# Expert routing in pieces beside the tiles, four more images normed in the head

## The diff under test

- The head now norms images 0 to 5 and routes pairs 0 and 1. Before it normed images 0 and 1 and routed pair 0, and images 2 to 5 and pair 1 were dealt with beside the tiles of group 0.
- Images stay in three buffers and are normed in place; before there were two, and a third for the normed image. In the head the four turns of an image go to four PSUM banks, and not to one.
- The six weight pieces are loaded straight to where their low parts will stand, with no wait on each other. Before they were staged in three buffers that other tiles own.
- GpSimd scatters pair 0 in four portions, with the power for images 3, 4 and 5 between them.
- Beside the tiles every part of a norm or a routing has a step of its own, by the table `BESIDE`: the beginning of a norm, the normalising and the logits are split in two, the places in two, the tile table in four, the pads in four.
- The 16 dependent additions over a pair's blocks become one scan over 8 x 17 values with a mask; so do the 8 additions over experts.
- Blocks of group 0 begin at step 42 of group 1, two in every three steps; before at step 24, one in every two.

```diff
+ROUTE = (NGROUPS * E, max(MOST), max(GTILES), NGROUPS * max(GTILES), E * (PT + 1))
+XS = 3
...
-        x = st.sb("x", [P, 2, KC, N])
-        xn = st.sb("xn", [P, KC, N])
+        x = st.sb("x", [P, XS, KC, N])
...
+        BESIDE = (
+            {"shift": {1: 2}, "exp": {2: 2}, "choose0": {3: 2}, "choose1": {4: 2}, "choose2": {5: 2}, "choose3": {6: 2},
+             "choose4": {7: 2}, "prefix": {8: 2}, "place0": {9: 2}, "place1": {10: 2},
+             "turn": {1 + i: 16 + i for i in range(8)},
+             "tiles0": {12: 1}, "tiles1": {14: 1}, "tiles2": {16: 1}, "tiles3": {18: 1},
+             "pads0": {15: 1}, "pads1": {17: 1}, "pads2": {19: 1}, "pads3": {21: 1}},
+            {"begin0": {0: 6, 4: 7}, "begin1": {1: 6, 6: 7}, "means": {2: 6, 7: 7}, "spread": {3: 6, 8: 7}, "vars": {4: 6, 9: 7},
+             "eps": {5: 6, 10: 7}, "normal0": {7: 6, 12: 7}, "normal1": {9: 6, 13: 7}, "logits0": {11: 6, 15: 7},
+             "logits1": {12: 6, 16: 7}, "turn": {13 + i: 24 + i for i in range(8)},
+             "shift": {17: 3}, "exp": {18: 3}, "choose0": {19: 3}, "choose1": {20: 3}, "choose2": {21: 3}, "choose3": {22: 3},
+             "choose4": {23: 3}, "prefix": {24: 3}, "place0": {25: 3}, "place1": {26: 3},
+             "tiles0": {28: 2}, "tiles1": {30: 2}, "tiles2": {32: 2}, "tiles3": {34: 2},
+             "pads0": {31: 2}, "pads1": {33: 2}, "pads2": {35: 2}, "pads3": {37: 2}, "load_x": {29: 8, 36: 9, 38: 10}})
...
         def block_at(step):
-            for g in range(NGROUPS - 1):
-                at = FIRST_TILE[g + 1] + (24 if g == 0 else 5)
-                n, odd = divmod(step - at, 2 if g == 0 else 1)
-                if odd == 0 and 0 <= n < MOST[g]:
-                    return FIRST_BLOCK[g] + n
-            return None
+            for n in range(MOST[0]):
+                if step == FIRST_TILE[1] + 42 + 3 * n // 2:
+                    return n
+            n = step - FIRST_TILE[2] - 5
+            return FIRST_BLOCK[1] + n if 0 <= n < MOST[1] else None
```

GpSimd:

```diff
-                for g in range(NGROUPS):
-                    for step in range(last_part(g) + 1):
-                        parts(g, step)
+                for n in range(3):
+                    root(n)
+                scatter(0, range(0, 5))
+                root(3)
+                scatter(0, range(5, 10))
+                root(4)
+                scatter(0, range(10, 14))
+                root(5)
+                scatter(0, range(14, PT))
+                scatter(1, range(PT))
+                scatter(2, range(PT))
+                root(6)
+                root(7)
+                scatter(3, range(PT))
```

VectorE, the sum over blocks and the head:

```diff
-                    link(nc.vector.tensor_copy(before[:, 0, :], base[:, :]))
-                    for c in range(PT):
-                        link(tt(before[:, c + 1, :] if c + 1 < PT else base[:, :], before[:, c, :], total[:, c, :], ALU.add))
+                    link(nc.vector.tensor_copy(totals[:, :, 1:PT + 1], total))
+                    link(nc.vector.tensor_copy(totals[:, :, 0], starts[:, g, :] if 2 * p == FIRST_IMG[g] else base[:, :]))
+                    link(nc.vector.tensor_tensor_scan(before[:, :, :].rearrange("p e c -> p (e c)"), mask,
+                                                      totals[:, :, :].rearrange("p e c -> p (e c)"), 0.0, ALU.mult, ALU.add))
+                    link(nc.vector.tensor_copy(base[:, :], before[:, :, PT]))
...
-                for step in range(HEAD):
-                    parts(parts_at(0, step, NAMES))
-                    for j in pieces_at(step):
-                        piece(j)
+                for n in range(2):
+                    norm_head(n)
+                    for k in range(KC):
+                        normal(n, k)
+                norm_head(2)
+                piece(0)
+                for k in range(KC):
+                    normal(2, k)
+                piece(1)
+                shift(0)
+                piece(2)
...
+                choose_all(0)
+                place0(0)
+                place1(0)
+                tiles0(0)
+                tiles1(0)
+                tiles2(0)
+                tiles3(0)
+                norm_head(3)
+                piece(3)
+                piece(4)
+                for k in range(KC):
+                    normal(3, k)
+                norm_head(4)
+                piece(5)
+                shift(1)
+                for k in range(KC):
+                    normal(4, k)
+                norm_head(5)
+                choose_all(1)
+                place0(1)
+                place1(1)
+                for k in range(KC):
+                    normal(5, k)
```

PE's head:

```diff
-                for step in range(HEAD):
-                    parts(parts_at(0, step, NAMES))
+                for n in range(2):
+                    means(n)
+                    variances(n)
+                logits(0, ALL)
+                means(2)
+                variances(2)
+                logits(1, ALL)
+                for n in range(2):
+                    for q in range(4):
+                        turn(n, q)
                 pe.wait_ge(sem("loaded"), 16 * len(loads))
+                prefix(0)
+                logits(2, ALL)
+                for q in range(4):
+                    turn(2, q)
+                means(3)
+                variances(3)
+                logits(3, ALL)
+                for q in range(4):
+                    turn(3, q)
+                means(4)
+                variances(4)
+                logits(4, ALL)
+                means(5)
+                variances(5)
+                prefix(1)
+                logits(5, ALL)
+                pe.wait_ge(sem("rows_ready"), 16)
+                pe.wait_ge(sem("slots_ready"), 2)
```

More of the change, by code:

```diff
@@ L917, in build_expert_layer, with halves @@
         y_ps = lambda n: bank(4 + n % 2)
+        turn_bank = lambda n, q: bank(q if n < 4 else 6)
+        norm_bank = lambda n: head_norm if n < 6 else small
+        prefix_bank = lambda p: bank(4) if p < 2 else small
+        moments = lambda n: moments_of[:, n % 2]
+        def halves(j):
+            name, k = pieces[j]
+            if name == "w2":
+                return w2[:, k, :, 0:C], w2[:, k, :, C:2 * C]
+            return [w13[:, i, k, :, (0 if name == "w1" else C):][:, :, 0:C] for i in range(2)]
@@ L932, in parts_at @@
[L932 to L940, removed]
@@ L954, in build_expert_layer, with beside @@
+        def beside(n, names):
+            g = group_of(n)
+            if g == len(BESIDE):
+                return []
+            return [(name, BESIDE[g][name][n - FIRST_TILE[g]]) for name in names if n - FIRST_TILE[g] in BESIDE[g].get(name, {})]
         FIRST_BLOCK = [NT * m for m in FIRST_IMG]
@@ L1031, in _ @@
                     load_piece(j)
-                sp.wait_ge(sem("const"), 3)
-                for g in range(NGROUPS):
-                    for i in range(SPARE):
-                        first_row = FIRST_ROW[g] + E * ROOM[g] + i * P
-                        sp.dma_start(taken[first_row:first_row + P, :], zeros[:, :]).then_inc(sem("spared"), 16)
-                for step in range(HEAD):
-                    parts(parts_at(0, step, ("logits", "tiles")))
-                    for j in pieces_at(step):
-                        if j + 3 < len(pieces):
-                            load_piece(j + 3)
+                load_x(2)
+                for j in range(3, len(pieces)):
+                    load_piece(j)
+                load_x(3)
+                load_x(4)
+                sp.wait_ge(sem("const"), 3)
+                pads(0, range(E))
+                spare_rows(0)
+                load_x(5)
+                spare_rows(1)
+                load_x(6)
+                spare_rows(2)
                 sp.wait_ge(sem("spared"), 16 * NGROUPS * SPARE)
@@ L1049, in _ @@
                         store_tile(step - LATE)
+                    if step == 6:
+                        load_x(7)
                     if step < T:
-                        parts(parts_beside(step, ("logits", "tiles")))
+                        for name, n in beside(step, ("load_x", "pads0", "pads1", "pads2", "pads3")):
+                            if name == "load_x":
+                                load_x(n)
+                            else:
+                                q = int(name[-1])
+                                pads(n, (2 * q, 2 * q + 1))
                     n = block_at(step)
@@ L1054, in _ @@
                         store_half(n // 4 - 1)
-                        if n // 4 % NH == 0:
+                        if n // 4 % NH == 0 and n // NT >= 2:
                             load_x(B + n // NT + 1)
@@ L1060, in _ @@
                         load_x(B + n // NH + 2)
-                for m in range(2):
-                    sp.wait_ge(sem(f"stored{m}"), 16 * NH * (B // 2))
+                for i in range(XS):
+                    sp.wait_ge(sem(f"stored{i}"), 16 * NH * len([m for m in range(B) if (B + m) % XS == i]))
                 for n, count in stored_rows(NGROUPS - 1):
```

(97 more changed lines are left out.)

246 lines of the change are left out of this document (107 added, 139 removed).

## What the kernel has to compute

```python
x = x + _L1_conv_ref(_gn(x), gate_w, w1, w2, w3)

def _L1_conv_ref(hidden_states, gate_w, w1, w2, w3):
    x = jnp.transpose(hidden_states, (0, 2, 3, 1)).reshape(-1, c)
    probs = jax.nn.softmax((x @ gate_w.T).astype(jnp.float32), axis=-1)
    rw, sel = jax.lax.top_k(probs, 2)
    rw = rw / jnp.sum(rw, axis=-1, keepdims=True)
    combine = jnp.sum(jax.nn.one_hot(sel, E, dtype=x.dtype) * rw[..., None], axis=1)
    for e in range(E):
        h = jax.nn.gelu(x @ w1[e].T, approximate=False) * (x @ w3[e].T)
        out = out + combine[:, e:e + 1] * (h @ w2[e].T)
```

## The kernel as it stood

| | before |
|---|---|
| time, median of 3 runs | 5058.05 us (5047.53 to 5060.06) |
| the profiled execution's own time | 5053.29 us |
| its span | 5051.3 us |
| PE, DVE, ACT, POOL busy | 4055.1, 3303.9, 1868.9, 1692.6 us |
| mean granted clock of TensorE | 0.842 |
| expert layer, first instruction to the next layer's first VectorE instruction | 1292.1 to 2079.1 us |
| first token tile turned on PE | 1408.8 us |
| last token tile turned on PE | 2009.2 us |

### One profiled run, no edit

The page is one execution under the profiler, slowest core; times in us unless marked ns, Lnnn a source line. Parts: engine busy times, 40 slices in busy tenths (PEclk is TensorE's granted clock), DMA queues, the critical chain, the costliest instruction groups (busy, mean ns, idle before and its releaser), DMA issues. The chain is left out here.

```text
span 5051.3 us, 75563 instructions
## 1 busy us (share of the span) xinstructions
PE 4055.1 (80%) x26950; PEld 1999.5 (40%) x26998; DVE 3303.9 (65%) x4353; ACT 1868.9 (37%) x3205; POOL 1692.6 (34%) x2099
## 2 busy tenths in 40 slices
PE   3887888887367798399995899999989669877986
PEld 2433333332255687277773222222223322232222
DVE  6777878887435467566663777676677557646664
ACT  1322222220123344100001667676667247515640
POOL 0222222222214224312221555454555335424420
PEclk7988899886568899699996989787898878888777
DMA  0000000000424346333325899897898488769842
GB/s 27 17 17 26 25 26 24 18 9 17 152 73 137 111 146 214 109 109 104 114 95 126 204 200 218 189 215 180 202 208 208 140 189 193 157 114 203 198 127 100
DMA packets 338575, 624.05 MB, mean 124 GB/s; under 512 B 177996, under 2 KB 223884, under 8 KB 331300
## 3 DMA queue, kind: packets, MB, share of 16 engines
q1 hardware_dynamic: 325924, 585.69, 45.8%
q0 software_dynamic: 12288, 33.57, 2.1%
HBM read 463.64 MB, written 155.45 MB: 123 GB/s over the span
## 5 line engine op out<-in xcount | busy, mean ns | idle before, releaser
L1932 POOL TENSOR_SCALAR g_kw<-g_kw 128x512 f32<-128x512 f32 x1536 | 944.5, 639 | 918.3 <-ACT g_kw L1918 686.3
L1918 ACT ACTIVATE g_vw<-ps,l_index 128x512 f32<-128x512 f32 x1536 | 968.4, 684 | 415.8 <-PE ps L1974 415.7
L1951 DVE SCALAR_TENSOR_TENSOR g_prod<-g_vw,ps 128x1024 f32<-128x1024 f32 x768 | 902.6, 1217 | 288.6 <-PE ps L1989 288.1
L1974 PE MATMUL ps<-g_coord,l_spread 80*128 80x512 f32 x1920 | 748.0, 492 | 122.1 <-DMA g_coord<-coords 122.1
L1974 PEld LDWEIGHTS ps<-g_coord,l_spread 80*128 80x128 f32 x1920 | 345.6, 214 | 911.6 <-ACT g_vw L1918 690.4
L1989 PE MATMUL ps<-g_kw,g_img 32*32 32x512 f32 x12288 | 513.8, 693 | 125.1 <-DVE g_prod L1951 98.9
L1792 PE MATMUL ps<-o_planes,o_w 128*128 128x512 f32 x2304 | 572.6, 410 | 28.9 <-DVE o_planes L1692 16.3
L1940 DVE TENSOR_SCALAR g_kw<-g_rows,l_index 128x1536 f32<-128x1536 f32 x384 | 391.8, 1020 | 303.2 <-DMA g_rows<-whole 302.8
L1792 PEld LDWEIGHTS ps<-o_planes,o_w 128*128 128x128 f32 x2304 | 442.6, 193 | 152.8 <-issue 16.3
L1999 PE MATMUL ps<-g_prod,l_fold 128*32 128x512 f32 x3072 | 472.2, 689 | 5.8 <-DVE g_prod L1951 4.7
L750 PE MATMUL ps<-l_rows_p,l_sel 72*128 72x512 bf16 x768 | 271.9, 442 | 176.8 <-DVE l_seen L617 88.3
(11 more groups left out here) (308 smaller groups left out, 4977.7 us busy)
## 6 DMA issues: line engine op xcount, KB each, us to landing
g_rows<-whole SPq DMA_DIRECT2D x1536, 192.0 KB, 4.7
coords<-o_parts SPq DMA_DIRECT2D x32, 1024.0 KB, 3.9
l_x<-xcur SPq DMA_DIRECT2D x24, 1024.0 KB, 6.1
g_coord<-coords SPq DMA_DIRECT2D x96, 256.0 KB
l_token<-taken SPq DMA_DIRECT2D x149, 128.0 KB, 2.2
given<-l_y SPq DMA_DIRECT2D x149, 128.0 KB
coords<-o_parts SPq DMA_DIRECT2D x32, 512.0 KB, 5.6
g_img<-dense SPq DMA_DIRECT2D x96, 128.0 KB, 4.3
```

The costliest lines, as they stand in the source:

```text
L1918: nc.scalar.activation(to, bank(a % RING), ACT.Relu, bias=index[:, 0:1]).then_inc(sem("ring_read"), 1)
L1932: nc.gpsimd.tensor_scalar(part, part, 1.0, 0.0, ALU.min, ALU.max).then_inc(sem("clamped"), 1)
L1951: nc.vector.scalar_tensor_tensor(prod[:, n % PB, 2 * half:2 * half + 2, :].rearrange("p r n -> p (r n)"), vw[:, n % VB, 2 * half:2 * half ...
L1974: nc.tensor.matmul(bank(a % RING), spread[:, h, c if kind == "v" else 4, :], coord[:, s % 2, t, j * HALF:(j + 1) * HALF], start=True, stop ...
```

## Measured

The edit saved 3.8% of the run time.

| | before | after |
|---|---|---|
| time, median (range) | 5052.79 us (5009.47 to 5060.06, 4 runs) | 4849.43 us (4838.32 to 4861.37, 4 runs) |
| ratio, 95% interval | | 0.9621 (0.9576 to 0.9666) |
| the profiled execution's own time | 5053.29 us | 4854.98 us |
| its span | 5051.3 us | 4853.1 us |

The change makes the kernel 3.8% faster. Every line is read from one profiled execution.

What follows compares the result with a forecast made beforehand. In-order engines waiting behind whole norms or routings, with PE's clock falling, were taken as the bound, seldom PE itself. From 5058 us, minus 89 (first tiles), minus 45 (next tiles), plus 6 (head) gave 4930 us, 80% range 4898 to 4968.

Steps and rivals of the forecast that it cites:

- the term of group 0: Expert layer, first 39 tiles: from about 206 us to 117 with norms and routing moved ahead, minus 89 us.
- the sign of the head's: Expert layer before the first tile: extra norms and logits put the first tile at 1415 us, plus 6 us.
- my 3.0 us: Predicted time per tile for the first 39 tiles, with 8 turns staying at about 1.1 us each.
- Group 1: Expert layer, next 71 tiles, with two norms, 14 us of logits and one routing: about 265 us to 220, minus 45.
- my 3.9 us: Time per tile read from the old profile for the stretch of 65 tiles after the first 37.
- The last group and the tail: End of the expert layer, where gathers and PE set the pace (134 of 144 us busy): claimed to stay unchanged.
- The layer: The expert layer, 1292 to 2079 us, the only place the change was said to act: minus 128 us.
- The in-order engines wait where a tile's step is followed by a whole norm: Tiles beside norms and routing: engines wait and PE's clock falls; 5.4 and 3.9 us a tile against 2.5 clean.
- The strongest way to the other side: Head's interleaved waits and scatters push the first tile 35 us later, tile steps stay slow: 5090 us; slower given 0.02.

## Afterwards

### Why the prediction was wrong

I forecast 4930 us and a range down to 4898, and 4849 us was measured. The direction was right, and most of the gain lies where it was expected. What failed is the size of the term of group 0, which was 22 us too small, and the sign of the head's, which was 12 us off. With the layer's measured 167 us the forecast would have been 4891 us, below the range even without anything outside the layer. The main cause of the measured outcome: beside the tiles of the first group PE had to stop for norms and routing, and ran slow behind each stop (57 of 217.5 us idle, at a granted clock of 0.80; after, 2 of 106.5 us at 0.99). Taking four norms and a routing out of there into the head brought 98 us of the layer's 167 us (measured with the parts bundled in steps as before: group 0 fell from 217.5 to 119.7 us; the scans are in it, and undoing them cost group 0 3.5 us). Giving each part that is left a step of its own brought another 41 us.

- **Group 0, said: 206 to 117 us, minus 89. Measured: 217.5 to 106.5, minus 111.** The mechanism was right, the term was mis-sized at both ends. The old price was a wrong sum: the window that I read holds 37 tiles in 203.3 us, 5.5 us each, and 39 at that rate take 214 us, not 206. The window also ends before a wait of 7.9 us for the first token of group 1. The new price was set at 3.0 us a tile, and it was 2.73: PE was busy 104 of 106.5 us at clock 0.99. The clean 2.5 us a tile make 97.5 us, the eight turns took 4.8 us and PE's idle time 2.2 us; 2 us are left. I had put a turn at 1.1 us from the head, where the clock is 0.50; beside the tiles, at 0.99, it took 0.6 us. The rest of my 3.0 us was an allowance with nothing behind it in the profile.
- **The head, said: 6 us longer. Measured: 6.2 us shorter.** This step had the wrong sign. With images 2 to 5 left out of the new head it took 99.9 us, and with them 116.4. So the moved work does cost 16.5 us. But the rest of the new head (images loaded ahead of the constants, weights loaded in place, turns into four banks, scans) saved 22.7 us against the 122.6 of before. Of these, 17.8 us are an earlier first scatter (45.4 us after the layer's start and not 63.2), where I had put scans and earlier weights at some 10 us together. 5.5 us of them are the first norm, which no longer waits for all constants and which the prediction left out. The other 4.9 us are a shorter row of 32 scatters (44.2 us and not 49.1): beside the subtractions of the weights three of them were stretched to 1.9 to 2.8 us, and six before. With the scans undone the first scatter of the changed kernel came 3.6 us later and the head took 6.7 us more; the shares of the weights and of the four banks were not measured. The powers between the scatters held GpSimd for 8 us (2.7, 2.7 and 0.7 us, and waits of 0.6, 1.5 and 0.2 us), but the tiles waited for PE's last logits, as I had said, and not for them.
- **Group 1, said: 265 to 220 us, minus 45. Measured: 263.0 to 215.4, minus 47.6.** The size was right, by luck in part. The 265 us are near the measured 263.0, but 71 tiles at my 3.9 us would be 277; the logits of two images took 7.4 us beside the tiles, at clock 0.98, and not the 14 us that I took from the head at 0.50. Steps of their own gave 28.2 us. 10.5 us came from the later blocks, which the prediction did not price: begun at step 24 with the parts bundled as before, VectorE stood 12.4 us for the first gather behind the scatter of pair 3. 8.9 us are open.
- **The last group and the tail, said: unchanged. Measured: 2.4 us shorter together.**
- **The layer: said minus 128, measured minus 167.3.** The difference of 39 us is 22 us of group 0, 12 us of the head, 2.6 us of group 1 and 2.4 us of the rest. Another 31 us of the 198 us between the spans lie in stages whose code did not change; over eight traces the stages behind the layer spread over 62 us, so they are no effect of the change that these runs could show, and no forecast from the change could have had them.
- **How far moving and pieces can be told apart.** The 98 us are for moving first. In the other order, with the four norms left beside the tiles and every part a step behind what it waits for, the first 36 tiles of group 0 already fell from 200.3 to 126.0 us (99.0 with the norms moved as well), but the whole group only to 180.5 us. Either way takes PE's stops away; of the kernels measured only those with the norms moved are also free of the long wait for the scatters, told below.
- **"The in-order engines wait where a tile's step is followed by a whole norm": right, but the length of the VectorE part is only one reason.** The other is a hand-off within one step: PE waits there for what VectorE has only begun. Cutting the parts small was not enough. With the four norms back beside the tiles in small parts, but with means in the step of the beginning and variances in that of the deviations, 36 tiles took 172.9 us. With the same work, each part one step behind the part of the other engine that it waits for, they took 126.0 us. Moving six parts of group 1 into the step of what they wait for cost 15.4 us with no work added. That is rather more than half of the 28.2 us that bundled steps cost in group 1. The length counts as well: in the kernel with bundled steps PE stood 7.4 us in group 1 for the splits of tiles, 6.0 us of it behind the whole tile table on VectorE, and in group 0 of the kernel before 11.9 us, 8.0 of it there.
- **The strongest way to the other side**, tile steps as slow as before with a later first token, did not come about in any part: the first token came 6 us earlier. (Its sum, 5058 and 35 us, is 5093 and not 5090.)

Why a pause of 3 us costs more than 3 us: with the four norms back beside the tiles and the hand-offs close, six matmuls behind a pause of 2.87 us took 2.92 us and not 1.55, with a granted clock of 0.51 over the next 6 us, that is near the lower of the two levels, 1.2 GHz and not 2.4. The Trainium skill, page "TensorE: Matmul & The Clock Gate", section "What's actually happening", puts it so: "the default state is throttled, and activity releases the throttle." The trace agrees: the clock was at its lower level behind the pause, and at 1.00 again once PE had worked.

Why one scan beats sixteen small additions: in the kernel before, 15 additions of 8 elements took 2.90 us, 0.19 us each with the step between them, and the scan of 136 elements takes 0.44 us, and two copies ahead of it 0.46 us. The Trainium skill, page "VectorE: DVE Perf Modes", section "The TRN2 errata — SBUF-src ops pay a fixed extra latency per instruction", tells of a fixed cost per instruction that does not grow with the size; the trace agrees, as 17 times the elements take 2.8 times the 0.16 us of one addition.

What moving bought beyond PE's time: pairs 1 and 2 are 64 scatters on GpSimd at 1.26 us, 81 us in a row. Group 0 now lasts 106.5 us in all. With the routing of pair 1 beside the tiles, each part a step behind what it waits for, the scatters began 88.6 us after the first gelu, and PE stood 43.6 us for the first token of group 1. Fast tiles and late scatters do not go together; routed in the head, pair 1 began to scatter 14 us before the first gelu.

### What to carry to other kernels

When in-order engines share a step, put each consumer's part one step behind its producer's part on the other engine, and cut long parts as well: here close hand-offs cost 15.4 us of the 28.2 us that bundled steps cost in group 1. Price a pause of PE at its length plus the matmuls behind it at the low clock. Take the price of a matmul from rows at the clock that it will run at (an image's logits took 7.0 us in the head and 3.7 us beside the tiles). Before making a stage faster, ask what other chain must end within it (here 81 us of scatters), and read the stage's length from one instruction per tile, not from round windows.

### What the runs showed that I had not expected

- The granted clock fell behind short pauses: after 2.87 us of idle PE the next 6.0 us ran at 0.51. There the clock had been at 1.00 only from 1396.7 us on, shortly before the pause. In the kernel with six parts of group 1 moved, the granted clock had been 0.99 through all of group 0; after 2.94 us of idle PE the next six matmuls took 2.84 us, where the six of the next tile took 1.56 us.
- GpSimd's power on 128 x 2 elements takes 0.7 us elsewhere, but 2.66 to 2.69 us three times in the head after. Each time VectorE had just begun a subtraction on 128 x 2048 elements of the weights, and the power ended about half a microsecond after it. The timeline of the kernel after:

```profile
1363.09 2.28 DVE L1352 TENSOR_TENSOR l_w<-l_w 128x2048 fp32r<-128x2048 f32 x1
...
1363.26 2.69 POOL L128 TENSOR_TENSOR l_moments<-l_moments,l_minus_half 128x2 f32<-128x2 f32 x1 [1.54 <-DVE l_moments L1305]
```

  The kernel before has the same with scatters: one begun 0.29 us after such a subtraction takes 2.84 us and not 0.96, and five more beside the other subtractions take 1.89 to 2.98 us. It looks as if GpSimd waits while VectorE works on such an operation; no run here took the subtraction away.
- Unchanged stages of about 2950 us differed by up to 62 us between executions (56 us among three on one chip), while stages of the expert layer with the same code repeated within 2 us.
